# VectorE's order in a step: reciprocal and scaling ahead of the sixth row maximum, queries' splitting behind it

## The diff under test

In VectorE's program of a step, `low_queries` moves from behind the fifth row maximum to behind the sixth, so that `invert` and `scale` and then the sixth maximum come before it. `residual` moves from behind the sixth maximum to behind the seventh, and `norm_stats2` from behind the seventh to behind the eighth. No operation is added or taken away.

```diff
                 maxima(3, 5)
-                if has(s + 4):
-                    low_queries(s + 4)
                 if k is not None:
                     invert(k)
                     scale(k)
                 maxima(5, 6)
+                if has(s + 4):
+                    low_queries(s + 4)
+                maxima(6, 7)
                 if k is not None:
                     residual(k)
-                maxima(6, 7)
+                maxima(7, 8)
                 if k is not None:
                     norm_stats2(k)
-                maxima(7, 8)
                 if gk is not None:
                     update(2 * gk)
```

## What the kernel has to compute

```python
h = layernorm(x) * (1 + ca) + sa                 # x: 8 sequences x 512 tokens x 128
c_kv = h @ W_dkv.T; q = h @ W_dq.T @ W_uq.T      # 16 heads of 8
q_lat = einsum('bqhd,hdl->bhql', q, k_eff)
attn = softmax(causal(einsum('bhql,bkl->bhqk', q_lat, c_kv) / sqrt(8)))
y = einsum('bhql,hld->bqhd', attn @ c_kv, v_eff)
x = x + ga * y
h = layernorm(x) * (1 + cb) + sb
for xt in h:                                     # 8 steps, one after the other
    c = sigmoid(f(xt, c)) * c + sigmoid(i(xt, c)) * tanh(g(xt, c))
x = x + gb * tanh(h @ wo.T + c @ uo.T + bo)
```

## Baseline

| | us |
|---|---|
| time, median of 3 runs | 139.12 (138.78 to 139.25) |
| the profiled execution's own time | 137.96 |
| its span on the slowest core, core 3 | 136.2 |
| TensorE matmul busy | 115.7 (85%) |
| VectorE busy | 84.5 (62%) |
| ScalarE busy | 60.9 (45%) |
| GpSimd busy | 50.0 (37%) |

### One profiled run, no edit

One profiled execution on the slowest core, in us unless ns is written; L12 is line 12 of the kernel. 1 busy time (PEld: TensorE's weight loads), 2 busy tenths in 40 slices (PEclk: granted clock), 3 DMA queues, 4 the chain that ended last, 5 costly groups with the idle time before them and its releaser, 6 DMA issues.

```text
span 136.2 us, 3270 instructions; the slowest of 8 cores (134.4 to 136.2 us)
## 1 busy us (share of the span) xinstructions
PE 115.7 (85%) x1210; PEld 91.2 (67%) x1210; DVE 84.5 (62%) x337; ACT 60.9 (45%) x132; POOL 50.0 (37%) x47
## 2 busy tenths in 40 slices
PE   6359897599686998997996799999999996999960
PEld 2147494568455686695695489879688785998640
DVE  6727539449896887948947733495955525065533
ACT  2201244254327487577564436452544544552230
POOL 8492355675838372961960700040100001010100
PEclk9955599999999999999999558999999999999996
DMA  3995037957878665744542604072000000000002
GB/s 83 212 294 202 2 138 187 263 187 167 295 177 276 143 177 173 148 158 123 111 159 93 139 2 159 0 187 54 0 2 5 0 12 0 0 5 0 5 0 79
DMA packets 8145, 15.04 MB, mean 110 GB/s; under 512 B 896, under 2 KB 1600, under 8 KB 8128
## 3 DMA queue, kind: packets, MB, share of 16 engines
q1 hardware_dynamic: 7552, 13.27, 35.1%
q10 hardware_dynamic: 576, 1.55, 4.3%
HBM read 10.30 MB, written 4.46 MB: 108 GB/s over the span
## 4 chain that ended last, share of the span: by engine, by line
PE 60%; DVE 18%; issue 8%; DMA 5%; ACT 4%; POOL 1%; POOLq 0%; SPq 0%; DVEq 0%; ACTq 0%
PE psM L750 21%; PE psB L750 12%; PE psA L750 9%; PE psY L750 8%; DMA W<-w 5%; DVE psA L548 4%; PE psG L750 3%; PE psG L897 3%; PE psM L760 2%; ACT hT L351 2%; DVE Qn L537 2%; ACT Qn L373 1%; DVE gsign L635 1%; DVE stat L520 1%; PE psM L807 1%
## 5 line engine op out<-in xcount | busy, mean ns | idle before, releaser
L548 DVE CUSTOM_DVE_ANT_0 psA<-psA,causal_a 128x256 f32<-128x256 f32 x64 | 35.5, 566 | 14.8 <-PE psA L750 14.4
L391 ACT ACTIVATE P<-psB 128x512 f32<-128x512 f32 x40 | 23.8, 597 | 20.4 <-PE psB L750 20.4
L750 PE MATMUL psA<-Kst,Qst 96*128 96x256 f32 x64 | 26.5, 440 | 5.7 <-DVE bm L548 5.7
L750 PE MATMUL psB<-Qst,Kst 98*128 98x256 f32 (+3 forms) x128 | 25.3, 310 | 0.0
L750 PEld LDWEIGHTS psB<-Qst,Kst 98*128 98x128 f32 x128 | 19.3, 197 | 2.9 <-issue 2.2
L294 POOL TENSOR_TENSOR Qst<-Qn,W 96x1024 fp32r<-96x1024 f32 x8 | 15.1, 1890 | 12.4 <-PE psB L750 10.5
L750 PEld LDWEIGHTS psA<-Kst,Qst 96*128 96x128 f32 x64 | 12.5, 199 | 8.9 <-DVE bm L548 7.9
L302 POOL TENSOR_TENSOR rstd<-varp,expo 128x1 f32<-128x1 f32 (+1 forms) x5 | 2.8, 567 | 40.3 <-DVE varp L594 40.3
L272 POOL TENSOR_TENSOR rstd<-varp,expo 128x4 f32<-128x4 f32 x8 | 8.1, 1012 | 17.0 <-DVE varp L527 16.8
L750 PE MATMUL psM<-share 128*128 128x384 bf16 (+2 forms) x46 | 13.9, 330 | 0.0
L750 PE MATMUL psY<-share 128*128 128x256 bf16 (+1 forms) x38 | 10.8, 356 | 1.0 <-POOL share L267 1.0
(11 more groups left out here) (132 smaller groups left out, 187.1 us busy)
## 6 DMA issues: line engine op xcount, KB each, us to landing
Kst<-scratch SPq DMA_DIRECT2D x24, 256.0 KB, 4.2
scratch<-Kn SPq DMA_DIRECT2D x8, 512.0 KB, 3.7
X<-xk SPq DMA_DIRECT2D x8, 256.0 KB, 5.0
W<-w ACTq DMA_DIRECT2D x1, 768.0 KB, 10.7
W<-w ACTq DMA_DIRECT2D x1, 384.0 KB, 6.3
XO<-xo SPq DMA_DIRECT2D x1, 256.0 KB, 4.4
out<-XO SPq DMA_DIRECT2D x2, 128.0 KB, 1.8
W<-w ACTq DMA_DIRECT2D x1, 199.0 KB, 5.3
```

The lines of the kernel that those rows point to most:

```text
L391: act.activation(P[b % 2][:, i], psB[:, (B_ITEMS * b + i) % 2], ACT.Exp, scale=SCALE)\
L548: dve.tensor_tensor_reduce(o, o, causal_a[:, 512 - n:512], 1.0, LOWEST, ALU.add, ALU.max, bm[:, b % 2, i:i + 1]).then_inc(S["a_reduced"], 1)
L750: return pe.matmul(o, l, r, start=start, stop=stop)
```

## Measured

Faster: a run takes 3.2% less time than it did.

The changed kernel takes 134.71 us (133.87 to 135.27, 6 runs) against 139.08 us (138.78 to 139.31, 6 runs) for the kernel before, measured beside it: a ratio of 0.968 [0.965, 0.972], or 4.4 us less. The profiled execution's slowest core has a span of 132.8 us, against 136.2.

What follows compares the result with a forecast made beforehand. TensorE was taken to set the pace, its chain of waits leaving it at the row maxima. Gains of 1.4 + 0.4 + 0.9 = 2.7 us gave a forecast of 136.4 us, range 134.6 to 138.7.

Steps and rivals of the forecast that it cites:

- step 2's gaps: TensorE's waits before A(7) and the next A(1), 1.15 and 0.73 us: about 1.4 of 1.88 us goes.
- half of a clock drop: Keys and weighed values behind step 2's gaps: at least 1.8 us hangs on the clock, 0.9 counted as gain.
- all other steps: Splitting's 0.42 us at most per step with queries, step 4 the statistics' 0.6, part hidden: 0.4 us in all.
- hidden behind ScalarE's chain to hT: At step 1 ScalarE's chain to hT ends the wait anyway, so part of the other steps' gain is hidden.
- The other side: Later statistics and splitting hold back GpSimd and VectorE, or a longer clock drop elsewhere: 1.8 us beyond returns, 139.8; slower 0.10.

## Afterwards

### Why the prediction was right, and where its terms missed

The forecast was 136.4 us, from 1.4 us for step 2's gaps, 0.9 for half of a clock drop and 0.4 for all other steps. The measured 134.7 us lies at the low end of its range (134.6 to 138.7). The direction and the mechanism in step 2 held; the second and third term were too small and the first too large. The kernel runs in steps from -4 to 7, and TensorE turns the maxima once in each. A(7) is the eighth and last block of row scores of a sequence, which TensorE may start once VectorE has taken the sixth row maximum; A(1) is the second block of the next sequence and needs the eighth maximum. "Mean core" is the mean of the eight cores' spans, where the time itself is that of the slowest core.

**The main cause.** VectorE runs its program in order, and it stood up to 2.2 us per step in front of the queries' splitting, for a ScalarE copy, with a row maximum queued behind it. In step 2 that maximum starts 1.2 us sooner once the wait is behind it, as soon as its scores are there. TensorE can't start the scores two items on without that maximum. With the splitting behind it, TensorE's idle time before the row scores falls from 5.7 to 2.6 us, and the clock drop that followed step 2's gaps is gone. Moving the splitting alone brought the kernel from 138.7 to 135.9 us; moving residual and statistics alone brought it to 137.9.

**Step 2's gaps: 1.4 us said, 1.1 measured.** The forecast had the eighth row maximum start 1.4 us sooner. It starts 1.06 us sooner against the fifth, and TensorE's gaps of 1.15 us before A(7) and 0.73 us before A(1) became one of 0.82: again 1.06. From the start of the sixth to that of the eighth maximum it took 2.29 us (71.67 to 73.96), not the 2.1 that were summed; 0.18 us of it lie between the start of the sixth maximum's readout and the splitting. And the sixth itself started 0.16 us later than said once the traces are laid over each other at the fifth (71.86 against 71.7).

**The clock drop: half of 1.8 us said, 1.6 measured.** In the kernel before TensorE's clock was granted at 0.56 of full speed on the mean of 75 to 80 us on one core, and at 0.60 to 0.79 between 74 and 82 us on all eight, right behind the two gaps; the lower level is 1.2 GHz of 2.4. After the change it is 1.00 on all eight. With the old order kept and TensorE given unread matmuls in those two gaps, the step behind them took 10.47 us instead of 12.05 on the mean core: 1.6 us are the clock alone. The Trainium skill (TensorE: Matmul & The Clock Gate, What's actually happening) says that the array's clock is gated by how busy TensorE has lately been, and that it knows two rates, half and full. The trace agrees: fillers that nobody waits for were enough to hold it. The forecast's 1.8 us came from two groups of matmuls on one core. That was core 3, where the drop was longest: its step took 13.15 us, and 10.48 with the fillers. Counting half was caution about whether one short gap would still trigger the drop; on none of 24 cores profiled with the new step 2 did it.

**The other steps: 0.4 us said, about 1.8 of the mean core's span measured.** This is the step of the prediction that failed. It priced the move there at the splitting's own 0.42 us at most. But the sixth maximum stood behind the wait for the copy as well, so the gaps before A(7) in steps -2 and -1 fell by 0.57 us each, from 1.05 to 0.48. The time up to the first turning of the maxima fell by 0.5 us in the mean (37.98 to 37.47), among cores that differ by 1.5 us in the kernel before and 2.4 in the changed one. From there to the next turning cores that kept their clock gained 0.24 (8.51 to 8.27), as the waits for the maxima's low part and before A(1) grew. The next stretch lost 0.10 (8.65 to 8.75), and the one after it gained at most 0.1. Steps 3 and 4 gave 0.22 and 0.29. In step 3 A(7) starts 0.20 us sooner after the turning of the maxima (8.65 instead of 8.85). In step 4 the late statistics alone are worth 0.50 us (9.39 to 8.89 with their move alone); the queries' move takes 0.23 back (9.39 to 9.62 with it alone), for a reason given below. With 0.57 for step -2 these come to 1.2 us, and in the profiled executions the other steps are worth 1.3 us of mean span. What the timed runs show beyond that, up to 1.8, is little more than their error (0.4), and its cause stays open; clock losses of single cores in the early steps are a candidate. With the new order only up to step 1 the kernel took 137.8 instead of 138.8 us and the mean core 1.3 us less.

That the time at step 1 was hidden behind ScalarE's chain to hT, the turned layernorm output, was right: the gap of 0.64 us before A(7) closed, but 0.22 us came back before A(1) and the wait for hT grew from 0.40 to 0.74, and from the turning in step 1 to that in step 2 it took 10.14 to 10.24 us before, on cores that kept their clock, and 10.14 or 10.15 after. The forecast also didn't price that it is the slowest of eight cores that counts. With the new order in step 2 alone the kernel took 137.0 us, though the mean core had 2.4 of its 4.2 us: the slowest core stood 1.7 us above the mean instead of 1.1. In the old order single cores lose clock in step 1 (10 of 40 profiled cores, none of 24 with the new order there). How the wait before A(7) in step 1, which costs nothing by itself, and that loss hang together was not isolated: it was the one early gap that was not filled.

**The other side.** The forecast feared that later statistics and later queries would hold back GpSimd and the next step's work on VectorE. No wait of TensorE in step 3 is ended by GpSimd, but VectorE was held, by a GpSimd instruction that runs beside it. The second layer's normalisation now starts 0.36 us into GpSimd's stacking of the queries and lasts 1.61 us instead of 0.41 (the section on the hardware shows it). It held back the maxima's low part, and may have cost TensorE 0.06 us: the stretch from the turning in step 3 to that in step 4 took 10.31 us, and 10.25 with the queries' splitting alone moved. The second case is the 0.23 us of step 4. There the first instruction of the state update starts 0.23 us sooner within the next stacking and is held as much longer, 1.23 us instead of 1.00, and TensorE's wait for the state grows from 0.17 to 0.40 us. So the feared price was real, and small. The figure of 139.8 us for that side does not follow from its terms: a loss of 1.8 us on top of the 139.1 of before would be 140.9, and with the 1.4 and 0.4 that the gaps return taken off it is 139.1.

### What to carry to other kernels

On an engine that runs in order, rank the pieces of a step by when their input is ready and by who waits for them: a small piece that waits for another engine costs not its own 0.4 us but all that is queued behind it, as far as nothing else takes its place: in step 1 of this kernel another wait did. Price an idle gap of TensorE with what follows it as well; unread matmuls in the gap show in one run which share is the wait and which the clock. When the time is that of the slowest of several cores, look at the mean of the cores too: here step 2, the early steps, and steps 3 and 4 added up in the mean within the error (2.4 + 1.3 + 0.5 = 4.2 us), and in the slowest core's time step 2 and the early steps gave 1.7 + 1.0 of 4.4 us.

### What the hardware showed unexpectedly

The same idle time of TensorE, in nearly the same place, cost clock or not. Gaps of 1.15 + 0.16 us, with residual and statistics alone moved, lost it on seven of eight cores; gaps of 0.53 + 0.77 us, with the queries' splitting alone moved, on none. The cut alone does not decide it: the eighth core kept its clock with 1.15 + 0.16 us, and which further condition it was stays open. Filling the early gaps was no cure either. With the gaps of steps -2 to 0 filled and the new order in step 2 alone, no core lost clock between 34 and 42 us (four of eight without the fillers), but four fell to 0.57 to 0.73 of full speed in 64 to 68 us (one without them). One execution of each does not show that the one follows from the other.

A VectorE instruction was held by a GpSimd one that runs beside it, and the new order moved one into that place. After, core 3, VectorE's normalisation and then, from GpSimd's timeline, the stacking of the queries:

```profile
76.23 1.61 DVE L602 TENSOR_SCALAR xn<-XO,mv,rstd 128x128 f32<-128x128 f32 x1
```

```profile
75.87 1.89 POOL L294 TENSOR_TENSOR Qst<-Qn,W 96x1024 fp32r<-96x1024 f32 x1
```

The same two before:

```profile
77.46 0.41 DVE L602 TENSOR_SCALAR xn<-XO,mv,rstd 128x128 f32<-128x128 f32 x1
```

```profile
75.89 1.89 POOL L294 TENSOR_TENSOR Qst<-Qn,W 96x1024 fp32r<-96x1024 f32 x1
```

The normalisation ends at 77.84, 0.08 us after the stacking (77.76); before, it began late in a stacking that ended at 77.78 and took 0.41. On every core of all eight profiles its end lies 0.08 or 0.09 us behind that of the stacking, wherever it began. The first instruction of the state update (line 609) does the same beside the next stacking. Core 3, GpSimd's stacking, VectorE's instruction and the TensorE matmuls that wait for the state, first before and then after:

```profile
88.25 1.89 POOL L294 TENSOR_TENSOR Qst<-Qn,W 96x1024 fp32r<-96x1024 f32 x1 [10.46 <-PE psB L750]
...
89.22 1.00 DVE L609 SCALAR_TENSOR_TENSOR uu<-G,state 128x64 f32<-128x64 f32 x1
...
90.67 0.88 PE L897 MATMUL psG<-state,W 128*128 128x64 f32 x6 [0.17 <-DVE state L615]
```

```profile
84.14 1.89 POOL L294 TENSOR_TENSOR Qst<-Qn,W 96x1024 fp32r<-96x1024 f32 x1 [6.38 <-PE psB L750]
...
84.88 1.23 DVE L609 SCALAR_TENSOR_TENSOR uu<-G,state 128x64 f32<-128x64 f32 x1
...
86.56 0.88 PE L897 MATMUL psG<-state,W 128*128 128x64 f32 x6 [0.40 <-DVE state L615]
```

Without a stacking beside it the instruction takes 0.22 us. On all eight cores it takes 1.23 us, and TensorE waits about 0.40, in the two kernels with the queries' splitting moved in step 3 (the whole change, and that move alone); in the other six it takes 0.99 to 1.02 us and TensorE waits under 0.2. The 128x4 addition of line 527 shows the same in step 2: 0.93 us against a median of 0.17, ending at 66.98 beside a stacking that ends at 66.95. The row maxima, which read the scores from PSUM, keep their usual length beside it: 0.70 us at 76.84 before. The Trainium skill (SBUF — State Buffer, SBUF: two separate sides) says that GpSimd shares a pair of ports with VectorE instructions that run in a mode with two ports, and with those that have two inputs in SBUF where GpSimd's own reads SBUF, and that the first to start keeps the pair for its whole instruction. The trace agrees, with the 1.61 us and the 1.23; whether the normalisation runs in a mode with two ports is not told by the profile.
